# A causal ALiBi attention with grouped keys, reorganised around packed 128x128 score blocks, in a four-stage transformer layer

**Profile.** The page is one execution under the profiler, slowest core; times in us unless marked ns, Lnnn a source line. Parts: engine busy times, 40 slices in busy tenths (PEclk is TensorE's granted clock), DMA queues, the critical chain, the costliest instruction groups (busy, mean ns, idle before and its releaser), DMA issues.

```text
span 4928.9 us, 78173 instructions; the slowest of 8 cores (4868.6 to 4928.9 us)
## 1 busy us (share of the span) xinstructions
PE 3658.9 (74%) x25438; PEld 2034.6 (41%) x25438; DVE 2025.9 (41%) x4808; ACT 1612.5 (33%) x2813; POOL 855.9 (17%) x800
## 2 busy tenths in 40 slices
PE   7989961269998993467777777777777117999899
PEld 3444431147774441233333333333333115777344
DVE  4444435733333453554443424232221673333345
ACT  2222210013331110125447484848586002223110
POOL 1111111255541220000000000000000134444221
PEclk9999985579999995566777787878888558999999
DMA  9777366479975764000000000000001648996566
GB/s 162 138 158 154 74 209 214 170 254 297 312 245 179 231 205 115 1 35 1 35 35 1 35 1 35 1 35 2 18 1 36 213 156 271 304 327 203 201 220 211
DMA packets 161038, 677.20 MB, mean 137 GB/s; under 512 B 26296, under 2 KB 34872, under 8 KB 142288
## 3 DMA queue, kind: packets, MB, share of 16 engines
q0 software_dynamic: 106128, 440.51, 31.2%
q1 hardware_dynamic: 54528, 231.71, 13.5%
HBM read 592.43 MB, written 251.17 MB: 171 GB/s over the span
## 4 chain that ended last, share of the span: by engine, by line
PE 59%; DVE 12%; DMA 10%; issue 7%; ACT 6%; DVEq 3%; another core or an unknown queue 1%; POOL 1%; POOLq 0%; ACTq 0%; SPq 0%
PE pf L1437 11%; PE pf L1812 8%; PE pf L1632 7%; PE pf L1828 7%; ACT b_PT L2002 6%; PE pf L1451 5%; PE pf L573 4%; DMA a_xl<-x 4%; PE pf L325 3%; PE pf L335 3%; DMA c_y<-yrows,f_slot 2%; DVE pf L1961 2%; PE pf L1845 2%; PE pf L691 1%; PE pf L1422 1%
## 5 line engine op out<-in xcount | busy, mean ns | idle before, releaser
L2002 ACT ACTIVATE b_PT<-pf,alibi_sb 128x512 bf16<-128x512 f32 (+2 forms) x1657 | 985.7, 674 | 428.6 <-PE pf L1812 251.8
L1828 PE MATMUL pf<-b_Vaug,b_PT 128*128 128x65 bf16 x5565 | 496.2, 210 | 352.7 <-ACT b_PT L2002 290.1
L1812 PE MATMUL pf<-b_QT,b_Kz 128*128 128x512 bf16 (+2 forms) x1657 | 705.9, 463 | 1.3 <-DVE b_Vaug L1948 1.0
L1828 PEld LDWEIGHTS pf<-b_Vaug,b_PT 128*128 128x128 bf16 x5565 | 335.7, 106 | 811.7 <-issue 803.5
L1961 DVE TENSOR_TENSOR pf<-pf,tri_bf 128x512 f32<-128x512 f32 (+2 forms) x512 | 308.9, 638 | 714.3 <-PE pf L1812 710.6
L1437 PE MATMUL pf<-t_T,t_w 128*128 128x256 bf16 x4992 | 575.3, 274 | 34.0 <-issue 33.6
L1437 PEld LDWEIGHTS pf<-t_T,t_w 128*128 128x128 bf16 x4992 | 485.6, 98 | 96.7 <-issue 40.1
L1632 PE MATMUL pf<-c_T,f_sw 128*128 128x512 bf16 x2048 | 450.8, 381 | 37.0 <-DMA c_T<-xTs 29.7
L1515 DVE TENSOR_TENSOR t_H<-pf,t_A 128x256 bf16<-128x256 f32 x312 | 132.4, 424 | 555.5 <-ACT t_A L1482 384.1
L1140 PE MATMUL pf<-idn_bf,r_n 128*128 128x128 bf16 x512 | 60.0, 309 | 401.7 <-DVE r_n L1215 368.8
L1380 POOL DMA_DIRECT2D r_w<-f_rw x2 | 1.8, 888 | 1928.7 <-SPq L250 1864.3
(11 more groups left out here) (270 smaller groups left out, 4505.4 us busy)
## 6 DMA issues: line engine op xcount, KB each, us to landing
r_x<-Xa SPq DMA_DIRECT2D x16, 2048.0 KB
c_x<-Xa SPq DMA_DIRECT2D x16, 2048.0 KB, 11.2
xrows<-blank POOLq DMA_DIRECT2D x1, 19968.0 KB, 68.1
a_xl<-x SPq DMA_DIRECT2D x8, 2048.0 KB, 33.9
a_xr<-x SPq DMA_DIRECT2D x32, 512.0 KB, 5.3
Xa<-a_xr SPq DMA_DIRECT2D x32, 512.0 KB, 3.8
w13b<-fw POOLq DMA_DIRECT2D x8, 2048.0 KB, 17.5
xTs<-r_T SPq DMA_DIRECT2D x16, 1024.0 KB, 5.6
```

The costliest lines, as they stand in the source:

```text
L1812: t.matmul(pf[b][:, 0:qc], Kz[:, h // 4, 128 * kts[ki]:128 * kts[ki] + 128], QTb[:, s_, qi * qc:qi * qc + qc], start=True, stop=True, skip ...
L1828: i = t.matmul(pf[b][0:qw, 65 * qt:65 * qt + 65], PT[prob_no[c, ji, ki] % 4][:, 128 * qt:128 * qt + qw], Vb[:, kt, h // 4, :], start=(ki = ...
L2002: s.activation(PT[u % 4][:, 0:qc], pf[b][:, 0:qc], AF.Exp, bias=alibi_sb[:, col:col + 1]).then_inc(drained[b], 1)
```

**Old kernel.**

| what | value |
|---|---|
| median of three runs | 4938.62 us (4926.25 to 4992.08) |
| the profiled execution: time, span of its slowest core | 4930.49 us, 4928.9 us |
| all cores: span, mean granted TensorE clock | 4868.6 to 4928.9 us, 0.826 to 0.830 |
| TensorE, VectorE, ScalarE, GpSimd busy | 74%, 41%, 33%, 17% of the span |
| first weight transpose of the second attention, after 40.8 us of waiting for Wq | starts at 1898.8 us |
| last output projection matmul of the second attention | starts at 3801.8 us |
| ScalarE exponentials of the second attention | 985.7 us busy in 1657 instructions |
| VectorE mask additions of the second attention | 308.9 us busy in 512 instructions |
| value matmuls of the second attention (65 columns each) | 5565; 190 ns the shortest, 262 the longest |

**Computes.**

```python
x = x + attn_a(layernorm(x)); x = x + ffn(layernorm(x))
x = x + attn_b(layernorm(x)); x = x + ffn(layernorm(x))

def attn_b(x, Wq, Wkv, Wo):              # 16 query heads of 64, 4 key/value heads, L = 4096
    q  = (x @ Wq.T).reshape(B, L, 4, 4, 64)
    kv = (x @ Wkv.T).reshape(B, L, 4, 2, 64)
    qk = 64 ** -0.5 * einsum('blgpd,bmgd->bgplm', q, kv[..., 0, :])
    qk = qk.reshape(B, 16, L, L)
    slopes = 2.0 ** (-0.5 * (arange(16) + 1))
    qk = qk + slopes[:, None, None] * tril(pos[None, :] - pos[:, None])
    score = softmax(where(causal, qk, -inf))
    return einsum('bgplm,bmgd->bgpld', score, kv[..., 1, :]).reshape(B, L, 1024) @ Wo.T
```

**Change tried.** The second attention is rewritten; the other three stages are as before.

- Scores are planned in blocks of 128 queries by 128 keys. `far_tiles` keeps a block per head and key distance, `b_regions` packs the pieces of one pair of heads into PSUM banks of 512 columns and takes the banks two at a time as a region of up to 1024 columns. Pairs of heads are taken in `PAIR_ORDER`, flat and steep in turn.
- ScalarE takes one exponential over a whole region, without a bias. The ALiBi term comes out of the score matmul: nine rows, in the half of the 128 rows that was zero, hold key position and slope in three bfloat16 parts each. The causal mask of a diagonal block is a TensorE matmul of the identity with a 128x128 triangle, added into PSUM.
- One list, `b_work`, gives the order for all engines. The projections of the next chunk and the output projection of the last one are cut in quarters of two matmuls and spread between the regions; the layer norm of the chunk after next is spread as well. Scores run two regions ahead of values; three probability tiles.
- All 16 scaled Q copies, now on VectorE, go to one tile per head. The two results of a pair are divided each by one VectorE multiplication and turned together, 128 rows at a time.
- Wq, Wk, Wv and Wo come transposed from the host, so the 160 weight transposes and their copies are gone; the four loads are issued at the stage's start by GpSimd.

The diff, cut to its core (removed lines stand in the kernel above):

```diff
-def kt_keep(slope, q0, qc, kt):
-    thr = 110.0 - slope * (qc / 2.0)
-    return slope * (q0 - (128 * kt + 127)) <= max(thr, 0.0)
+PAIR_ORDER = (7, 0, 6, 1, 5, 2, 4, 3)
+def far_tiles(h):
+    slope = 2.0 ** (-(h + 1) / 2.0)
+    return int((110.0 / slope + 127.0) // 128.0)
+def b_pieces(c, h, NT):
+    out = []
+    for kt in range(NT * c + NT):
+        qa, qb = max(0, kt - NT * c), min(NT, kt + far_tiles(h) - NT * c + 1)
+        if qb > qa:
+            out.append((h, kt, qa, qb))
+    return out
+def b_regions(c, NT):
+    banks = []
+    for i in PAIR_ORDER:
+        bins = []
+        for p in sorted(b_pieces(c, 2 * i, NT) + b_pieces(c, 2 * i + 1, NT), key=lambda p: p[2] - p[3]):
+            def room(b):
+                return NT - sum(x[3] - x[2] for x in b)
+            fit = sorted((b for b in bins if room(b) >= p[3] - p[2]), key=lambda b: (room(b), b[0][0] != p[0]))
+            if fit:
+                fit[0].append(p)
+            else:
+                bins.append([p])
+        banks += sorted(bins, key=lambda b: sum(x[0] % 2 for x in b) / len(b))
+    out = []
+    for n in range(0, len(banks), 2):
+        region = []
+        for half, bank in enumerate(banks[n:n + 2]):
+            at = 512 * half
+            for h, kt, qa, qb in bank:
+                region.append((h, kt, qa, qb, at))
+                at += 128 * (qb - qa)
+        out.append(region)
+    return out
...
+def alibi_rows(S, CH):
+    key = np.arange(S)
+    kal = np.stack([128.0 * (key // 128)] * 3 + [1.0 * (key % 128)] * 3 + [np.ones(S)])
+    kal = np.concatenate([kal, np.ones((2, S))]).astype(np.float32)
+    slope = 2.0 ** (-(np.arange(16) + 1.0) / 2.0)
+    sl = bf16_parts(slope[:, None].repeat(S, 1))
+    sq = bf16_parts(-slope[:, None] * np.arange(S)[None, :])
+    qal = np.stack(sl + sl + sq).reshape(9, 16, S // CH, CH).transpose(2, 0, 1, 3)
+    return kal, qal
...
+                def beside(c):
+                    ps = [("p", c + 1, k) for k in p_order] if c + 1 < NCH else []
+                    os_all = [("out", c - 1, k) for k in range(8)] if c else []
+                    os_ = os_all
+                    groups = ps[0:7]
+                    ps = ps[7:]
+                    while ps or os_:
+                        groups += ps[0:1] + os_[0:1]
+                        ps, os_ = ps[1:], os_[1:]
+                    quarters = [g + (qr,) for g in groups for qr in range(4)]
+                    spread = 1.0 if os_all else 1.0 - 3.0 / len(plan[c])
+                    out = [(spread * (i + 0.5) / len(quarters), q_) for i, q_ in enumerate(quarters)]
+                    if c + 2 < NCH:
+                        out += [(0.05 + 0.1 * j, ("st", c + 2, j, 0)) for j in range(NT)]
+                        out += [(0.5, ("rs", c + 2, 0, 0))]
+                        out += [(0.55 + 0.07 * j, ("xn", c + 2, j, 0)) for j in range(NT)]
+                        out += [(0.65 + 0.07 * j, ("turn", c + 2, j, 0)) for j in range(NT)]
...
+                def b_work():
+                    out = [("st", 0, j, 0) for j in range(NT)] + [("rs", 0, 0, 0)]
+                    out += [("xn", 0, j, 0) for j in range(NT)] + [("turn", 0, j, 0) for j in range(NT)]
+                    for i, k in enumerate(p_order):
+                        out += [("p", 0, k, qr) for qr in range(4)]
+                        if i < NT:
+                            out.append(("st", 1, i, 0))
+                        if i == 6:
+                            out.append(("rs", 1, 0, 0))
+                        if 7 <= i < 7 + NT:
+                            out.append(("xn", 1, i - 7, 0))
+                        if 9 <= i < 9 + NT:
+                            out.append(("turn", 1, i - 9, 0))
+                    out += [("sc", 0, 0, 0), ("sc", 0, 1, 1)]
+                    turns = []
+                    for s_, (c, r) in enumerate(where):
+                        if r == 0:
+                            side, nr = beside(c), len(plan[c])
+                        if s_ + 2 < len(where):
+                            out.append(("sc",) + where[s_ + 2] + (s_ + 2,))
+                        out.append(("pv", c, r, s_))
+                        for pi, piece in enumerate(plan[c][r]):
+                            h = piece[0]
+                            if last[c, h] == (s_, pi):
+                                while turns and pair_no[turns[0][1:]] <= pair_no[c, h // 2] - 2:
+                                    out.append(("pair",) + turns.pop(0)[1:] + (0,))
+                                out.append(("nrm", c, h, 0))
+                                if last[c, h ^ 1] <= (s_, pi):
+                                    turns.append((s_ + 3, c, h // 2))
+                        while turns and turns[0][0] <= s_:
+                            out.append(("pair",) + turns.pop(0)[1:] + (0,))
+                        while side and side[0][0] * nr < r + 1:
+                            item = side.pop(0)[1]
+                            if item[0] == "out" and item[2:] == (0, 0):
+                                while turns and turns[0][1] < c:
+                                    out.append(("pair",) + turns.pop(0)[1:] + (0,))
+                            out.append(item)
+                    out += [("pair", c, i, 0) for _, c, i in turns]
+                    return out + [("out", NCH - 1, k, qr) for k in range(8) for qr in range(4)]
...
+                    banks = {"open": None, "last": 7}
+                    def side_bank(stays):
+                        b = 13 - (banks["open"] or banks["last"])
+                        if stays:
+                            banks["open"] = b
+                        else:
+                            banks["last"] = b
+                        return b
+                    for kind, c, k, q_ in b_work():
...
+                        elif kind == "p":
+                            if q_ == 0:
+                                if k == p_order[0]:
+                                    for b, n in ends_of([("bturn", c, j) for j in range(NT)]):
...
+                        elif kind == "sc":
+                            if k == 0:
+                                for b, n in ends_of([("bp", c, i) for i in range(14)]):
+                                    t.wait_ge(drained[b], n + 1)
+                                t.wait_ge(ld_qal[c % 2], 64 * (c // 2 + 1))
+                                if c == 0:
+                                    t.wait_ge(ld_tri, 16)
+                                    t.wait_ge(ld_kal, 64)
+                            b, n = fills.take(("sc", q_), 2 * (q_ % 2))
                             t.wait_ge(drained[b], n)
+                            for h, kt, qa, qb, at in plan[c][k]:
+                                bank, col = b + at // 512, at % 512
+                                i = t.matmul(pf[bank][:, col:col + 128 * (qb - qa)],
+                                             Kz[:, h // 4, 128 * kt:128 * kt + 128],
+                                             QB[c % 2][:, h, 128 * qa:128 * qb], start=True, stop=True,
+                                             skip_group_check=True)
+                                if kt == NT * c + qa:
+                                    i = t.matmul(pf[bank][:, col:col + 128], idn_bf[:], tri_bf[:],
+                                                 start=False, stop=True, skip_group_check=True)
                             i.then_inc(filled[b], 1)
+                        elif kind == "pv":
+                            b, n = fills.at["sc", q_]
+                            t.wait_ge(drained[b], n + 1)
+                            for pi, (h, kt, qa, qb, at) in enumerate(plan[c][k]):
+                                begin = first[c, h] == (q_, pi)
+                                b = 4 + h % 2
+                                if begin:
+                                    b, n = fills.take(("bo", c, h), b)
+                                    t.wait_ge(drained[b], n)
+                                for qt in range(qa, qb):
+                                    col = at + 128 * (qt - qa)
+                                    i = t.matmul(pf[b][:, 65 * qt:65 * qt + 65], PT[q_ % 3][:, col:col + 128],
+                                                 Vb[:, kt, h // 4, :], start=(begin and qt == qa), stop=False,
+                                                 skip_group_check=True)
+                                if last[c, h] == (q_, pi):
+                                    i.then_inc(filled[b], 1)
...
+                        elif kind == "p" and q_ == 3:
+                            b, n = fills.at["bp", c, k]
                             v.wait_ge(filled[b], n + 1)
...
+                        elif kind == "nrm":
+                            b, n = fills.at["bo", c, k]
+                            v.wait_ge(filled[b], n + 1)
+                            pn = pair_no[c, k // 2]
+                            if pn >= 2:
```

(138 more changed lines are left out.)

360 lines of the change are left out of this document (164 added, 196 removed).

**Forecast.** Early chunks were taken as bound by TensorE and VectorE, the last two by ScalarE: 900 to 950 us. With 65 us start, 20 tail and some waits the stage takes about 1080 instead of 1950, leaving 4070 us, range 3930 to 4240.

**After the run.** The kernel now needs 20.4% less time.

The time after is 0.7964 of the time before, 95% interval 0.792 to 0.8008. The medians of ten runs each are 3980.27 us (3915.54 to 4192.28) after and 4956.34 us (4911.39 to 5076.47) before; they hold runs in which the cores of one die were slower at a lower granted clock, and the ratio leaves these out. The profiled execution after took 3895.5 us, its slowest core 3893.9 us, against 4928.9 us.

What follows compares the result with a forecast made beforehand.

Steps and rivals of the forecast that it cites:

- the factor of TensorE's clock: Second attention: a granted clock of 0.85 for TensorE's dense work, turning 820 us into about 960.
- No engine is full in it: Second attention before the change, about 1950 us: phases take turns, small jobs wait for PSUM, mask and turn.
- Blocks and regions: Second attention after the change: about 5690 blocks in some 720 to 740 regions.
- ScalarE, 760 us: Exponentials of the new second attention: about 1.03 to 1.05 us for each 1024 columns, 760 us in all.
- TensorE 820 us at full clock: New second attention: blocks 480 us, projections and output 280, turns and masks 60.
- about 960 at a clock of 0.85: New second attention: TensorE's 820 us of work at the clock that the old last chunk (0.88) suggested.
- The sum by chunk, 900 to 950 us: New second attention: time summed by chunk, early ones bound by TensorE and VectorE, the last two by ScalarE.
- waits at the handover of regions: New second attention: some waits between regions, added with start and tail to reach about 1080 us.
- Start 65 us, tail 20 us: Start and end of the new second attention: 65 us and 20 us added to the sum by chunk.
- Chunks bound by TensorE and VectorE early, by ScalarE late: New second attention: TensorE and VectorE bound the early chunks, ScalarE the last two.
- The way to end slower, a clock that stays at half: Second attention: TensorE needs 1640 us, VectorE copies and start exposed; stage 2115 us, whole 5100; chance of slower 0.01.

**Why the prediction was right, and what it sized wrongly.**

The forecast was 4070 us in a range of 3930 to 4240, and 3980 us came out. It was right in direction, order of size and place, and too high on the stage: 1950 to 1080 us forecast, 1944 to 929 us measured from the stage's first load to the next stage's. That the whole agrees better than the stage is luck: its median of ten lies 65 us above the fastest run, and that run, 3915.54 us, is a little under the range. The step that missed is the factor of TensorE's clock. By the forecast's own prices it cost 60 to 110 of the 150 us by which the stage was over-estimated; waits allowed for and nearly absent are the rest.

**Main cause.** Most of the gain that single runs account for is that the second attention no longer has waits with nothing behind them. Its inside, from its first layer-norm turn to its last output matmul, fell from 1785 to 906 us. Two chains of kernels lead there. Down from the old kernel: masks taken off the way from score to exponential, together with the weights from the host, 1785 to 1591 us, 194 less (67 in the new order, with smaller masks); scores of the next head ahead of the last values of this one, 170 us less; the bias of the exponential left out, 90 us less, to 1331 (in the change its work is done by the score matmul). Up from the new kernel: projections at the chunk's start instead of spread between the regions, 906 to 1036 us, 130 more. That is 584 of 879 us.

The last 295 us lie between the kernels of 1331 and 1036 us and have no run of their own, so their cause is not shown; packing the blocks into regions is among what differs. The traces of core 5 say where they lie. Between the last exponential of a chunk and the first of the next ScalarE has none for 366 us in all in the one and, in gaps of projections, 269 in the other, so some 100 us are there. The other 200 are within the scores, where the exponentials are busy 825 us against 678 and the mask matmuls 188 against 96. Work that went with the rewrite fits: 1657 tiles had 796,000 columns, the 5687 blocks of 128 have 728,000; 416 masks of 512 columns and 96 narrower ones became 512 of 128 columns (about 168,000 columns fewer, an estimate of 70 us at 0.215 us for 512); in the old order, with masks on TensorE, TensorE waited 119.6 us for the layer norm, of which 50.7 are the start of the stage, so some 69 inside; and ScalarE spent 38 us on Q, which VectorE now does.

Over the whole inside TensorE stood idle 452 us before and 54 after, and its busy time fell from 1334 to 853 us while its mean granted clock rose from 0.77 to 0.99. No run separates the clock from the waits that it rose with.

Another 130 us lie ahead: the first layer-norm turn stands 18 us behind the stage's start instead of 148. With the weights transposed by the host in the old order it stood 40 us behind, so nearly all of this is the weights.

**"No engine is full in it" — right.** Before, TensorE's granted clock inside was 0.77 and ScalarE was busy 1026 of 1786 us; after, TensorE is busy 98% and more from 2100 to 2600 us.

**Blocks and regions — right, and slightly high.** 5690 blocks and 720 to 740 regions were counted; there are 5687 value matmuls and 714 exponentials.

**ScalarE, 760 us — slightly high.** An exponential of 1024 columns lasts 1.02 us where 1.03 to 1.05 were worked out, and in a row one begins before the one ahead has ended, four in 3.98 us: 702 us for 714.

**TensorE 820 us at full clock — right; "about 960 at a clock of 0.85, which the last chunk (0.88) suggests for dense work" — the step that failed.** The clock in that chunk was below 1 because the chunk itself had gaps, at job borders and masks; it was no property of dense work. With the masks on TensorE the last chunk of the old order had a clock of 0.96, and with scores of the next head ahead of the last values of this one too 0.99, at TensorE busy 165 of 185 us. Over the whole inside the steps were 0.77, 0.90, 0.93 and, in the new order, 0.99, with 1.00 from 1960 us to the last output projections. From first exponential to last output matmul the new stage takes 853 us, near the 820 of the sum at full clock; the forecast's 1080 held 995 for it. The sum by chunk, 900 to 950 us, does not follow from its terms either: TensorE alone had 960, and the longer engine of each chunk can't sum to less. At full clock the forecast's prices (85 ns a block, an eighth of 340 us for each chunk, 1.04 us a region, the longer of the two engines) give 838 us, an estimate from the blocks and regions of each chunk. So the clock is 60 to 110 of the 995, and 45 to 95 were for waits at the handover of regions. The profile before held the evidence: the dense expert stages, with TensorE busy 90% and more, showed a clock of 0.9 and over in its slices. The Trainium skill (TensorE: Matmul & The Clock Gate, "What's actually happening") says that the default state is throttled and activity releases the throttle. The traces agree: 0.51 in the 148 us of the kernel before in which TensorE was busy 39 (core 7, 1858 to 2006 us), 1.00 where it is busy 98% and more.

**Start 65 us, tail 20 us — right, and slightly low.** The first exponential starts 71 us behind the stage's start, and the stage ends 24 us behind the last.

**Chunks bound by TensorE and VectorE early, by ScalarE late — half right.** ScalarE is busy 95% in the last chunk. VectorE bounds none: in the first it is busy 27 of 39 us.

**The way to end slower, a clock that stays at half — did not come.** In the old order a stretch at half clock did make TensorE slower than ScalarE (a tile with its mask every 1.07 us in the kernel with masks on TensorE, while tiles follow every 0.62 us at full clock). The new order never fell into it once filled.

**Two named parts of the change did little.** Flat and steep pairs in turn: 903 to 906 us without, 904 to 907 with. One exponential over 1024 columns for two over 512: 10 us.

**What to carry to other kernels.**

Look for waits with nothing behind them: count how often the engine that should pace the work waits for the *first* tile of something (152 times here, for 168 jobs), and let the next job, head or projection start ahead of the last results of this one. An addition on another engine between two that pace the work cost 67 us here even with a look-ahead of two, so put it into the matmul if it is small. Size a dense stage with TensorE's clock of dense stages in the same profile, not with that of the gappy stage which is to be replaced.

**What the runs showed of the hardware.**

Exponentials out of PSUM, 1485 of 1657 of them over 512 columns, have a median of 702 ns with their bias in a tile and 598 ns without, in kernels that differ in nothing else. The Trainium skill (ScalarE: Activation LUTs, "What ACT_TABLE_LOAD costs") states about 93 ns for each such pointer operand; the traces are near it, with 104.

In a row they take less each, and the bias costs there as well: 28 of 512 columns without a bias take 14.38 us, 0.51 each, though each has a wait of its own, and ten with a bias 6.22 us, 0.62 each.

```profile
2935.97 14.38 ACT L1980 ACTIVATE b_PT<-pf 128x512 bf16<-128x512 f32 x28 [0.25 <-PE pf L1827]
```

Two halves of 512 columns so take 1.02 us, and one exponential of 1024 columns is hardly cheaper, at 0.995 us in a row of four.

The granted clock changes within a few microseconds. In the timeline of the old order (3204 to 3212 us) four value matmuls took 0.43 us and a few microseconds later 0.28 us, with the same work in both stretches; before the first, TensorE had waited 0.93 and 0.55 us for exponentials.
